# Edge stages of a two-part graph network: GpSimd writes a scratch of 512 words and waits for it ahead of each group of four gathers

### What is the reference?

```python
def _cgconv(x, edge_index, Wf, bf, Ws, bs):
    j, i = (edge_index[0], edge_index[1])
    z = jnp.concatenate([x[i], x[j]], axis=-1)
    m = jax.nn.sigmoid(z @ Wf + bf) * jax.nn.softplus(z @ Ws + bs)
    agg = jax.ops.segment_sum(m, i, num_segments=x.shape[0])
    return x + agg
...
def gat_conv(x, src, dst, edge_attr, W, We, att_s, att_d, att_e, bias):
    ...
    alpha = a_src[src2] + a_dst[dst2] + a_edge
    alpha = jax.nn.leaky_relu(alpha, NEG_SLOPE)
    amax = jax.ops.segment_max(alpha, dst2, num_segments=n)
    ex = jnp.exp(alpha - amax[dst2])
    den = jax.ops.segment_sum(ex, dst2, num_segments=n)
    p = ex / den[dst2]
    out = jax.ops.segment_sum(xl[src2] * p[..., None], dst2, num_segments=n)
    return out.mean(axis=1) + bias
```

### What was edited?

Ahead of each group of four gathers, in all four edge stages, GpSimd writes zeros to a tile of 128 x 512 words that nothing else reads, and waits for the end of that write before it goes on. This is done 32 times a batch, 1,664 times in all.

```diff
+def pause(k, pool, s_pause):
+
+    k.nc.gpsimd.memset(k.onehot_t[:, 0, :, :].rearrange("p i c -> p (i c)"), 0.0).then_inc(s_pause, 1)
+    pool.wait_ge(s_pause, 1)
+    pool.sem_clear(s_pause)
+
...
+    s_pause = k.sem(n + "pause")
...
                     if s % GROUP == 0:
-
+                        pause(k, pool, s_pause)
                         wait(pool, s_X, b * BGROUPS + (s // GROUP - UNROLL + 1))
                         pool.sem_inc(s_turn, 1)
...
-    s_turn = k.sem(n + "turn")
+    s_turn, s_pause = k.sem(n + "turn"), k.sem(n + "pause")
...
                     if s % GROUP == 0:
+                        pause(k, pool, s_pause)
                         wait(pool, e_m, (b - 1) * BGROUPS + (s // GROUP + 1))
                         pool.sem_inc(s_turn, 1)
```

### Where does the old version spend its time?

One profiled execution on the slowest core, in us unless ns is written; L12 is line 12 of the kernel. 1 busy time (PEld: TensorE's weight loads), 2 busy tenths in 40 slices (PEclk: granted clock), 3 DMA queues, 4 the chain that ended last, 5 costly groups with the idle time before them and its releaser, 6 DMA issues. The chain is left out here.

```text
span 11489.6 us, 139086 instructions
## 1 busy us (share of the span) xinstructions
PE 5317.0 (46%) x26859; PEld 4406.5 (38%) x26860; DVE 4739.1 (41%) x13904; ACT 2985.7 (26%) x8193; POOL 6587.7 (57%) x6800
## 2 busy tenths in 40 slices
PE   2566666666666666664133333333413333333333
PEld 1444544454455544553132333333413333332332
DVE  6444445445444444444133333333333333333336
ACT  1333333333333333332011111111201111111112
POOL 0666666665666666663555655555444555555551
PEclk6777777777777777776555555555555555555555
DMA  3322222222222222222222222222112222222221
GB/s 113 78 66 67 66 64 67 66 65 74 65 66 65 67 66 66 67 65 64 63 60 55 61 58 57 59 60 57 42 49 57 58 59 57 59 59 55 59 60 33
DMA packets 447387, 717.29 MB, mean 62 GB/s; under 512 B 192550, under 2 KB 230170, under 8 KB 445659
## 3 DMA queue, kind: packets, MB, share of 16 engines
q0 software_dynamic: 214032, 440.06, 15.8%
q1 hardware_dynamic: 227996, 262.21, 8.6%
q10 hardware_dynamic: 5193, 13.44, 0.3%
HBM read 682.39 MB, written 32.79 MB: 62 GB/s over the span
## 5 line engine op out<-in xcount | busy, mean ns | idle before, releaser
L1023 POOL DMA_INDIRECT big<-xl_table,idx_stage x3328 | 3211.3, 965 | 2316.3 <-ACT msg L1182 1330.1
L645 POOL DMA_INDIRECT big<-q_table,idx_stage x3328 | 3331.1, 1001 | 1573.9 <-issue 956.0
L1236 PE MATMUL bank<-msg,onehot 128*128 128x66 f32 x6656 | 1648.2, 418 | 2059.5 <-issue 1353.2
L1236 PEld LDWEIGHTS bank<-msg,onehot 128*128 128x128 f32 x6656 | 1507.1, 325 | 2075.4 <-issue 1549.5
L1144 DVE TENSOR_TENSOR wide<-wide,bank 128x66 f32 x3328 | 742.4, 223 | 2567.9 <-issue 1657.1
L745 PEld LDWEIGHTS bank<-big,wide 128*128 128x128 f32 x6656 | 1192.5, 246 | 1060.5 <-issue 1060.1
L742 PE MATMUL bank<-big,ident 128*128 128x512 f32 x1664 | 1206.8, 809 | 686.9 <-DMA big<-q_table,idx_stage 506.1
L745 PE MATMUL bank<-big,wide 128*128 x6656 | 1234.9, 333 | 444.1 <-issue 421.8
L755 PE MATMUL bank<-msg,onehot 128*128 128x67 f32 (+1 forms) x6656 | 1114.8, 308 | 664.5 <-issue 650.0
L755 PEld LDWEIGHTS bank<-msg,onehot 128*128 128x128 f32 x6656 | 1084.0, 236 | 671.4 <-issue 664.9
L540 DVE TENSOR_TENSOR onehot<-iota,dst_rel 128x512 f32<-128x512 f32 x1664 | 1147.0, 690 | 191.1 <-issue 181.6
(11 more groups left out here) (210 smaller groups left out, 3042.0 us busy)
## 6 DMA issues: line engine op xcount, KB each, us to landing
wide<-rel_rows SPq DMA_DIRECT2D x416, 256.0 KB
big<-rel_rows SPq DMA_DIRECT2D x416, 256.0 KB
big<-q_table,idx_stage POOLq DMA_INDIRECT x3328
big<-xl_table,idx_stage POOLq DMA_INDIRECT x3328
big<-in_edge_attr ACTq DMA_DIRECT2D x12, 1024.0 KB, 4.8
q_table<-wide SPq DMA_DIRECT2D x12, 1024.0 KB, 5.2
xl_table<-big SPq DMA_DIRECT2D x12, 520.0 KB, 5.1
edge_rows<-big SPq DMA_DIRECT2D x1, 3341.0 KB, 11.8
```

The costliest lines, as they stand in the source:

```text
L645: pool.indirect_dma_start(out=ring[:, u, s % GROUP, :], out_offset=None, in_=k.q_table, in_offset=bass.IndirectOffsetOnAxis(ap=k.idx_stage ...
L1023: pool.indirect_dma_start(out=buf[:, s, :], out_offset=None, in_=k.xl_table, in_offset=bass.IndirectOffsetOnAxis(ap=k.idx_stage[:, s:s + 1 ...
L1236: last_one = nc.tensor.matmul(sum_bank[c % UNROLL][:, i * P:i * P + C + 2], k.onehot[:, c % UNROLL, i, :], k.msg[:, c % UNROLL, i, 0:C + 2 ...
```

### What were the times without the change?

| | before |
|---|---|
| time, median of 3 runs | 11495.66 us |
| profiled execution, its time | 11491.6 us |
| its span | 11489.6 us |
| GpSimd (POOL) busy | 6587.7 us (57%) |
| TensorE matmul (PE) busy | 5317.0 us (46%) |
| VectorE (DVE) busy | 4739.1 us (41%) |
| ScalarE (ACT) busy | 2985.7 us (26%) |
| DMA engines, mean busy in a slice | 1 to 3 tenths |

### What happened to the run time?

The kernel now needs 3.2% more time.

The changed kernel takes 11867.11 us (median of 8 runs, 11852.56 to 11876.71) against 11496.46 us before (median of 8 too): a ratio of 1.0323, 95% interval 1.0312 to 1.0334. It is slower by 371 us. The profiled execution has a span of 11878.8 us. TensorE's granted clock hardly differs: 0.611 of full speed on average against 0.613 before; between 290 and 2900 us (the first CG stage) 0.74 against 0.75, and between 6000 and 8200 us (the first GAT stage) 0.50 in both, which is the lower level, 1.2 GHz. So the clock doesn't explain the difference.

A forecast was written before the change was run, and what follows sets the result against it. GpSimd was taken to set the pace: 1082 us of pauses less 1246 us of waits gives 164 us less, 500 less if the write partly hides; about 170 less was taken, so 11330 us, range 11050 to 11850.

The forecast's parts named there:

- about 1246 us of GpSimd's waits for other engines to vanish: CG and GAT stages: GpSimd's waits for the ring, 616 us, and about 630 us of waits for ScalarE can nearly vanish.
- GpSimd's gathers set the time: Edge stages: gathers and the idle time before them set the pace, 4905 us in CG and 5528 us in GAT.
- TensorE is held up while gathers follow back to back: Edge stages: a backlog of gathers starves other engines, TensorE idling 2.5 us before a single matmul; spacing them relieves 1246 us.
- 616 us in the CG stages: CG stages: GpSimd's waits for the ring, 530.2 and 86.1 us, taken as waiting that may go.
- short gaps: GAT stages: GpSimd's gaps of 6 us waiting for ScalarE's messages, about 630 us of 1330, taken as able to go.
- the scoring chain of a batch: GAT stages: some 27 us a batch of GpSimd's waits for ScalarE's messages, 700 us, taken to stay.
- the pause costs 0.65 us: Ahead of each of 1,664 groups: write 0.53 us, gap 0.42 in place of 0.30, 1082 us in all on GpSimd.
- the write might hide in part in the usual gap: At each pause: the write's start hides in the 0.30 us gap, pause 0.45 us, 750 us in all, sum 500 us less.
- a mean distance of about 1.41 us between gathers would be enough: Edge stages: spacing gathers from 1.25 to about 1.41 us keeps the backlog short, so 1246 us of waits can nearly vanish.
- The strongest way to the other side: Each gather starves, not spacing: a third of waits relieved gives 12080 us, two thirds 11670; chance of slower overall 0.42.

### Why was the prediction wrong?

The prediction was 11330 us, 1.4% faster. It took the pause (the write of 512 words and GpSimd's wait for it, ahead of each four gathers) to cost 0.65 us, and about 1246 us of GpSimd's waits for other engines to vanish. The kernel became 3.2% slower. The step that failed is the cost of the pause.

The main cause of the measured outcome: a pause costs 1.17 us of GpSimd's stream, 1947 us over 1,664 groups, and GpSimd had only 1508 us of waits to give back. With the gathers 79 us shorter in all, that adds up to 360 us more, where 371 were measured. With the write cut from 512 words to one, and the wait kept, a pause costs 0.75 us, the waits fall nearly as far (499 us against 438), and the kernel takes 11221.48 us, 2.35% faster than before. With a second pause of 512 words behind the first it takes 12905.68 us.

- That GpSimd's gathers set the time: right. With two pauses in place of one the time rose by 1039 us for 1115 us more of pause.
- That TensorE is held up while gathers follow back to back, that a break in the gathers lets it go on, and that GpSimd's waits fall with that: right, and by more than was taken. TensorE's idle "issue" time fell from 3685 to 116 us, and GpSimd's own waits from 1946 to 438 us: 1508 us less, where 1246 was the most that had been foreseen. What was foreseen went nearly whole: 605 of 616 us in the CG stages, and in the GAT stages 626 us of short gaps, where 630 had been foreseen. The rest came from the scoring chain of a batch, whose share of the waits was taken as fixed at 27 us a batch, 700 us; it fell from 684 us to 407, about 17 us in each of 24 waits. TensorE now comes to a scoring with all earlier work done: it is idle for 3412 us ahead of the 26 scorings. With the semaphore raised and waited for but nothing written, both sums stayed (3682 and 1961 us), so neither the added instructions nor a wait that is met at once does it.
- That the pause costs 0.65 us: this is the step that failed. The write was sized well (0.54 us against 0.53). The gap behind it was taken as 0.42 us, from a gather behind a copy whose end GpSimd did not have to await at that place. Behind a write that GpSimd waits for it is 0.93 us. With the same write but the wait put two gathers later the gap was 0.16 us, so 0.77 us of the 1.17 is the wait. The term was mis-sized by 0.52 us, 865 us in all. The trace of the kernel before held the right kind of row, where a CG stage starts and a gather follows a copy that it does wait for, 0.80 us behind it:

```profile
283.75 0.23 POOL L647 COPY idx_stage<-src_idx 128x64 int32<-128x64 int32 x1 [44.91 <-POOLq L473]
284.79 0.97 POOL L645 DMA_INDIRECT big<-q_table,idx_stage  x1 [0.80 <-POOL idx_stage L647]
```

  With this gap the pause is 0.53 + 0.80 - 0.30 = 1.03 us, 1714 us in all, and even with 1246 us of waits gone the sum is about 11960 us: slower, and not faster.
- That the write might hide in part in the usual gap and the pause cost 0.45 us (0.35, had it hidden wholly in the 0.30): with the wait right behind the write nothing was hidden. With the wait two gathers later 0.14 us was, and the pause cost 0.40 us.
- That a mean distance of about 1.41 us between gathers would be enough: not tested there, but near it. At 1.35 us (the write waited for two gathers later) TensorE's "issue" time was still 3458 us and GpSimd's waits 1089 us; at 1.44 us (the one-word write) they were 1446 and 499 us. But the mean isn't all: at 1.45 us, with four pauses ahead of each sixteen gathers, the "issue" time was 2490 us.
- The strongest way to the other side (the waits stay and the pauses add up, 11670 to 12080 us) had the right sign and the wrong reason; that its times enclose the measured one is luck. It kept the waits and the small pause. What came was hardly any wait and a pause nearly twice as long. With the pause rightly sized and its own relief the sum would have been 11496 + 1947 - 1246, about 12200 us; the larger relief (262 us more) and gathers 79 us shorter in all bring it to about 11860 us, near the 11867 that were measured.

The stages differ, which the prediction's sum over all of them hid. In the CG stages 832 pauses cost 973 us against 616 us of waits in all, so they had to lose at this price (350 us slower). In the GAT stages as many stood against 1330 us, of which 903 went (46 us slower). With the one-word write the CG stages lose 49 us and the GAT stages gain 299.

The Trainium skill's page "Perfetto Trace Analysis" says in its section "DMA Instruction — SWDGE (GPSIMD)", on DMAs that GpSimd issues, that such an instruction's row in the profile ends when its descriptors (the orders to the DMA engines) have been generated, not when the data has moved. The trace of the changed kernel agrees: the last gather of a batch ends at 7308.91 and VectorE's scoring, which waits for its data, starts at 7310.55:

```profile
7307.96 0.95 POOL L1032 DMA_INDIRECT big<-xl_table,idx_stage  x1 [0.30 <-issue]
7308.90 0.55 POOL L560 MEMSET onehot_t<- 128x512 f32 x1
7310.55 0.37 DVE L1089 TENSOR_TENSOR work<-big,onehot_t 128x128 f32<-128x128 f32 x1 [117.20 <-DMA big<-xl_table,idx_stage]
```

Read so, the 0.95 us for which GpSimd is busy with a gather are the making of its descriptors and not the transfer. The row also shows who waits now: VectorE has been idle for 117.20 us.

The Trainium skill's page "DMA: Bandwidth & Descriptors", in its section "Anatomy of one DMA — SWDGE (gpsimd) path", gives about 2.0 us plus the bytes at 436 GB/s for one such DMA; for the 64 KB of a gather (128 rows of 512 bytes) that makes an estimate of 2.15 us. From the start of this gather to VectorE's start the trace has 2.59 us, 0.44 us more.

### What carries over to other kernels?

When one engine issues gathers back to back and TensorE sits idle for "issue" in the middle of its work, breaks in the issuing can pay. But a pause on the engine that sets the time is paid nearly in full (1039 of 1115 us here). Add its whole price (write, wait, and the gap until that engine issues again) and set it against the waits that this engine has, stage by stage. Take the gap from a row with the same kind of dependence, waited for or not. Then make the pause no longer than the waits need to reach their floor; here 0.75 us took the waits from 1946 to 499 us, and 1.17 us only to 438.

### What did the runs show of the hardware that was not expected?

- A gather that GpSimd starts after waiting for its own write comes 0.93 us behind the write; with the wait two gathers later, 0.16 us; a second write comes about 0.1 us behind a write that was waited for; and a wait for a semaphore that is already up costs nothing that can be seen (gap 0.30 us, the usual one). The gaps would fit that part of the preparing of a gather overlaps with what runs ahead of it unless GpSimd has to wait; no run shows this by itself.
- Gathers that follow each other every 1.25 us hold up TensorE, though not at once. View by windows of the kernel before (stretch and length; busy and count of TensorE, its weight loads, VectorE, ScalarE and GpSimd; granted clock, DMA share, GB/s):

```profile
7186.00:7195.00 9.00, 9.00 (x54) 8.82 (x54) 5.36 (x17) 5.17 (x24) 6.44 (x7) 0.50 0.35 96
7195.00:7222.00 27.00, 3.95 (x17) 3.42 (x16) 2.33 (x7) 1.19 (x5) 20.60 (x22) 0.50 0.25 63
7222.00:7226.00 4.00, 0.72 (x3) 0.61 (x4) 0.00 (x0) 0.00 (x0) 0.09 (x1) 0.50 0.07 16
7226.00:7232.00 6.00, 4.77 (x29) 4.61 (x28) 3.71 (x13) 4.95 (x22) 2.83 (x3) 0.50 0.25 66
```

  In the first 8 us of a run of gathers (from 7186.73) TensorE is busy throughout, with the DMA engines at 0.35. Then it is busy for 3.95 us of 27, with the DMA engines at 0.25 and the same clock. It stays slow for another 4 us after GpSimd has stopped (0.72 us busy, DMA at 0.07), and then goes on. So neither the bytes nor the clock explain it, and what TensorE lacks in such a stretch stays open. That it sets in late, ends late, and depends both on the mean distance and on the length of a run would fit a backlog that grows while gathers are issued and drains in a break; no run measured such a backlog.
- Whether VectorE and ScalarE are held up themselves isn't shown. They are busy for 2.33 and 1.19 us of the 27, but the long idle times there are put down to "remote" (8.00 to 20.52 us), so to a release by another engine. Over the whole span VectorE's idle "issue" time fell with the change from 2821 to 492 us, and ScalarE's rose from 769 to 1417 us.
